# A CIN tower in float32 on one core: the form of the first chunk's paired loads, and the order and shape of the last matmuls

### Which function is being tuned?

```python
def _cin_forward(x, Ws, bs):            # x: (512, 32, 16)
    x0 = x; h = x; xs = []
    for i in range(3):                  # W0: 128x1024, W1 and W2: 128x2048
        z = (x0[:, :, None, :] * h[:, None, :, :]).reshape(B, F * G, E)
        y = relu(einsum('oc,bce->boe', Ws[i], z) + bs[i][None, :, None])
        x_keep, h = (y[:, :64], y[:, 64:]) if i != 2 else (y, y)
        xs.append(x_keep)
    return sum(concatenate(xs, axis=1), axis=2)          # (512, 256)
z = _cin_forward(e, ...)
h = concatenate([z, dense_ctx], axis=1)                  # (512, 272)
h = maximum(h @ W_top1 + b_top1, 0)                      # (512, 512)
h = maximum(h @ W_top2 + b_top2, 0)                      # (512, 256)
y = h @ W_top3                                           # (512, 1)
```

### Which lines change?

The sixteen loads of `x_pair` for chunk 0, each of one tile to all 128 partitions, become the eight loads of `load_pair`, each of four tiles to 64 partitions, and use its semaphores. The second weight load of `w_direct` is issued beside the first, ahead of the first gather's store, and no longer behind the sixteen loads. `BUSY` goes from 40 to 64. In the first dense layer the four matmuls with `dense_parts` are issued together, ahead of the products with `sum01`. The second half of the second dense layer's relu moves from ScalarE to VectorE. The last layer, sixteen instructions for eight matmuls of 128 weights columns (`hid2`) by 1 moving column, becomes two matmuls with the column of `W_top3` as weights and `hid2` as 512 moving columns, summed in one bank; its result is 1 partition by 512, where it was 128 by 4, and VectorE copies it once.

```diff
--- before.py
+++ after.py
@@ -19,7 +19,7 @@
 
 Z_SLOTS, PAIR_SLOTS, X_SLOTS = 5, 3, 4
 X0_LOADS, SMALL, TOPS = GROUP + 1, 2, COPIES + 2
-BUSY = 40
+BUSY = 64
 AHEAD = 3
 
 F32 = mybir.dt.float32
@@ -170,7 +170,7 @@
         dense_rows = sb("dense_rows", [P, BATCH // P, COPIES, EMBED])
         dense_high = sb("dense_high", [COPIES * EMBED, BATCH], F32R)
         dense_parts = sb("dense_parts", [COPIES * EMBED, BATCH], F32R)
-        result = sb("result", [P, BATCH // P])
+        result = sb("result", [1, BATCH])
 
         wt1_high = sb("wt1_high", [P, 2, N], F32R)
         wt1_low = sb("wt1_low", [P, 2, N], F32R)
@@ -203,7 +203,7 @@
         x_bank = psum("x_bank")
         spare = psum("spare")
         dense_bank = spare
-        out_bank = [acc[2], h1]
+        out_bank = acc[2]
         top_bank = [h1, h2[0], x_bank, spare]
         rep_bank, rot_bank = x_bank, [acc[1], acc[2], h2[0], h2[1]]
 
@@ -218,7 +218,6 @@
         first_here, sel_here, x0_here = sem("first_here"), sem("sel_here"), sem("x0_here")
         spread, first_copied = sem("spread"), sem("first_copied")
         x_stored = [sem("x_stored_even"), sem("x_stored_odd")]
-        first_pair_here = [sem(f"first_pair_here_{k}") for k in range(GROUPS)]
         xp_here = [[sem(f"xp_here_{b}_{k}") for k in range(GROUPS)] for b in range(2)]
         start_made, start_done = sem("start_made"), sem("start_done")
         z_made, first_made = sem("z_made"), sem("first_made")
@@ -230,10 +229,10 @@
         sum01_made, sum2_made = sem("sum01_made"), sem("sum2_made")
         top1_done, hid1_made, hid1_rounded, hid1_ready = (sem("top1_done"), sem("hid1_made"), sem("hid1_rounded"),
                                                           sem("hid1_ready"))
-        top2_done, hid2_ready, top3_done = sem("top2_done"), sem("hid2_ready"), sem("top3_done")
+        top2_done, hid2_act, hid2_dve, top3_done = sem("top2_done"), sem("hid2_act"), sem("hid2_dve"), sem("top3_done")
         top_rounded, top_split, sum_rounded, sum_split = (sem("top_rounded"), sem("top_split"), sem("sum_rounded"),
                                                           sem("sum_split"))
-        half_result, result_ready, out_stored = sem("half_result"), sem("result_ready"), sem("out_stored")
+        result_ready, out_stored = sem("result_ready"), sem("out_stored")
 
         def slot_of(pair):
             return pair.split % PAIR_SLOTS
@@ -266,7 +265,9 @@
             sp.dma_start(idx[:], idx_in).then_inc(idx_here, 16)
             sp.dma_start(row0[:], row0_in).then_inc(idx_here, 16)
             sp.dma_start(flat(w0), w0_in).then_inc(w0_here, 16)
-            sp.dma_start(flat(w_direct[:, 0:TILES]), w12_in[0]).then_inc(w12_here[0], 16)
+            for layer in range(2):
+                sp.dma_start(flat(w_direct[:, layer * TILES:(layer + 1) * TILES]), w12_in[layer]).then_inc(
+                    w12_here[layer], 16)
 
             def load_pair(c, k):
                 sp.wait_ge(x_stored[c % 2], 32 * (c // 2 + 1))
@@ -278,14 +279,9 @@
             sp.wait_ge(gather_done[0], 16 * GATHERS)
             sp.dma_start(x_first, gathered[:, 0].rearrange("p j e -> p (j e)")).then_inc(first_here, 16)
             store_x(sp, 0)
-            sp.wait_ge(x_stored[0], 32)
-            x = x_dram[0]
-            for t in range(TILES):
-                both = bass.AP(x.tensor, x.offset + t * N, [[ROT * N, 2], [0, HALF], [1, N]])
-                sp.dma_start(x_pair[:, 0, t, :], both).then_inc(first_pair_here[t // GROUP], 16)
-            sp.dma_start(flat(w_direct[:, TILES:2 * TILES]), w12_in[1]).then_inc(w12_here[1], 16)
-            for k in range(GROUPS):
-                load_pair(1, k)
+            for c in range(2):
+                for k in range(GROUPS):
+                    load_pair(c, k)
 
             for step in PLAN:
                 if step.layer == 1 and step.k == 0 and step.chunk + 2 < CHUNKS:
@@ -307,7 +303,7 @@
             for dst, src in tops:
                 sp.dma_start(dst, src).then_inc(top_here, 16)
             sp.wait_ge(result_ready, 1)
-            sp.dma_start(out.rearrange("(p m) o -> p (m o)", p=P), result[:]).then_inc(out_stored, 16)
+            sp.dma_start(out.rearrange("b o -> o b"), result[:]).then_inc(out_stored, 16)
             sp.wait_ge(out_stored, 16)
 
         @block.gpsimd
@@ -373,10 +369,7 @@
             def products(step):
                 chunk, k = step.chunk, step.k
                 if step.layer == 1:
-                    if chunk:
-                        dve.wait_ge(xp_here[chunk % 2][k], 32 * ((chunk + 1) // 2))
-                    else:
-                        dve.wait_ge(first_pair_here[k], 16 * GROUP)
+                    dve.wait_ge(xp_here[chunk % 2][k], 32 * (chunk // 2 + 1))
                 if k == 0:
                     dve.wait_ge(h_ready[step.layer - 1], chunk + 1)
                 h = h1 if step.layer == 1 else h2[chunk % 2]
@@ -442,11 +435,11 @@
             split_top(sum_rounded, 2, sum2[:], sum2_high, sum2_low, sum_split)
             for m in range(4):
                 split_top(hid1_rounded, m + 1, hid1[:, m, :], hid1_high[:, m, :], hid1_low[:, m, :], hid1_ready)
+            dve.wait_ge(top2_done, 2)
+            nc.vector.tensor_scalar(out=hid2[:, 1, :], in0=acc[1][:], scalar1=bt2[:, 1:2], scalar2=0.0,
+                                    op0=ALU.add, op1=ALU.max).then_inc(hid2_dve, 1)
             dve.wait_ge(top3_done, 1)
-            nc.vector.tensor_copy(result[:], out_bank[0][:, 0:BATCH // P]).then_inc(half_result, 1)
-            dve.wait_ge(half_result, 1)
-            nc.vector.tensor_tensor(result[:], out_bank[1][:, 0:BATCH // P], result[:],
-                                    ALU.add).then_inc(result_ready, 1)
+            nc.vector.tensor_copy(result[:], out_bank[0:1, :]).then_inc(result_ready, 1)
 
         @block.scalar
         def _(act):
@@ -544,9 +537,8 @@
                                      bias=bt1[:, m:m + 1]).then_inc(hid1_made, 1)
                 act.wait_ge(hid1_made, m + 1)
                 nc.scalar.activation(hid1_high[:, m, :], hid1[:, m, :], ACT.Copy).then_inc(hid1_rounded, 1)
-            for m in range(2):
-                act.wait_ge(top2_done, m + 1)
-                nc.scalar.activation(hid2[:, m, :], acc[m][:], ACT.Relu, bias=bt2[:, m:m + 1]).then_inc(hid2_ready, 1)
+            act.wait_ge(top2_done, 1)
+            nc.scalar.activation(hid2[:, 0, :], acc[0][:], ACT.Relu, bias=bt2[:, 0:1]).then_inc(hid2_act, 1)
 
         @block.tensor
         def _(pe):
@@ -628,10 +620,10 @@
             pe.wait_ge(dense_ready, 1)
             pe.wait_ge(top_split, 3)
             for m in range(4):
-                cols = slice(m * P, (m + 1) * P)
-                nc.tensor.matmul(top_bank[m][:], wd_parts[:, cols], dense_parts[:], start=True, stop=False)
-                three_products(top_bank[m], (wt1_high[:, 0], wt1_low[:, 0]), cols, (sum01_high, sum01_low),
-                               False, False)
+                nc.tensor.matmul(top_bank[m][:], wd_parts[:, m * P:(m + 1) * P], dense_parts[:], start=True, stop=False)
+            for m in range(4):
+                three_products(top_bank[m], (wt1_high[:, 0], wt1_low[:, 0]), slice(m * P, (m + 1) * P),
+                               (sum01_high, sum01_low), False, False)
             pe.wait_ge(sum_split, 1)
             for m in range(4):
                 three_products(top_bank[m], (wt1_high[:, 1], wt1_low[:, 1]), slice(m * P, (m + 1) * P),
@@ -646,12 +638,10 @@
                     if k == 3:
                         op.then_inc(top2_done, 1)
 
-            for k in range(2):
-                pe.wait_ge(hid2_ready, k + 1)
-                for m in range(4):
-                    rows = hid2[:, k, :].rearrange("p (b m) -> p m b", m=4)[:, m, :]
-                    op = nc.tensor.matmul(out_bank[k][:, m:m + 1], rows, wt3[:, k:k + 1], start=True, stop=True)
-            op.then_inc(top3_done, 1)
+            pe.wait_ge(hid2_act, 1)
+            nc.tensor.matmul(out_bank[0:1, :], wt3[:, 0:1], hid2[:, 0, :], start=True, stop=False)
+            pe.wait_ge(hid2_dve, 1)
+            nc.tensor.matmul(out_bank[0:1, :], wt3[:, 1:2], hid2[:, 1, :], start=False, stop=True).then_inc(top3_done, 1)
 
 
 def kernel(**inputs):
```

### What does the profiler show before the change?

One profiled execution on the slowest core, in us unless ns is written; L12 is line 12 of the kernel. 1 busy time (PEld: TensorE's weight loads), 2 busy tenths in 40 slices (PEclk: granted clock), 3 DMA queues, 4 the chain that ended last, 5 costly groups with the idle time before them and its releaser, 6 DMA issues.

```text
span 633.4 us, 3860 instructions
## 1 busy us (share of the span) xinstructions
PE 538.8 (85%) x1350; PEld 260.6 (41%) x1350; DVE 358.9 (57%) x212; ACT 136.4 (22%) x194; POOL 191.9 (30%) x162
## 2 busy tenths in 40 slices
PE   3804312479799999999999999999999999999998
PEld 3301100135345454545454544545454545454446
DVE  1201110176494949585767768594949494948531
ACT  1110000033312231313131314040413222220303
POOL 5760000044643435251616070707162020200000
PEclk9666656579899999999999999999999999999999
DMA  4341116939587879797979697879697877550200
GB/s 132 48 133 50 50 50 150 206 93 247 149 215 147 216 166 228 146 229 153 221 151 231 147 230 153 220 158 223 151 217 158 208 186 163 132 132 4 69 0 0
DMA packets 35170, 94.45 MB, mean 149 GB/s; under 512 B 7937, under 2 KB 15105, under 8 KB 27217
## 3 DMA queue, kind: packets, MB, share of 16 engines
q1 hardware_dynamic: 27984, 91.47, 60.2%
q0 software_dynamic: 4096, 1.06, 1.9%
q10 hardware_dynamic: 3072, 1.70, 1.0%
HBM read 92.04 MB, written 2.10 MB: 149 GB/s over the span
## 4 chain that ended last, share of the span: by engine, by line
PE 78%; SPq 12%; DMA 5%; ACT 1%; DVE 1%; POOL 1%; issue 1%; DVEq 0%
PE acc L567 69%; SPq L285 11%; PE acc L578 6%; DMA x_pair<-x_scratch 4%; POOL gathered L317 1%; DVE z L385 1%; PE acc L588 1%; PE acc L583 1%; ACT h L479 0%; DMA gathered<-in_table,rows_all 0%; DMA row<-in_row 0%; DMA x_scratch<-gathered 0%; PE acc L653 0%; PE h L653 0%; PE h L588 0%
## 5 line engine op out<-in xcount | busy, mean ns | idle before, releaser
L567 PE MATMUL acc<-z,w_direct 128*128 128x512 f32 x1024 | 459.1, 609 | 79.7 <-DVE z L385 74.3
L567 PEld LDWEIGHTS acc<-z,w_direct 128*128 128x128 f32 x1024 | 199.5, 196 | 330.1 <-issue 262.2
L385 DVE TENSOR_TENSOR z<-h,x_pair 128x2048 f32<-128x2048 f32 (+1 forms) x65 | 145.0, 2252 | 213.6 <-ACT h L479 129.5
L330 POOL TENSOR_TENSOR z_low<-z,z_high 128x1024 fp32r<-128x1024 f32 x30 | 70.2, 2362 | 320.4 <-ACT z_high L465 320.4
L317 POOL DMA_INDIRECT gathered<-in_table,rows_all x128 | 121.5, 949 | 40.5 <-issue 35.4
L385 DVE TENSOR_TENSOR z<-h_odd,x_pair 128x2048 f32<-128x2048 f32 x32 | 72.4, 2283 | 8.9 <-ACT h_odd L479 8.8
L385 DVE TENSOR_TENSOR z<-h_even,x_pair 128x2048 f32<-128x2048 f32 x32 | 72.2, 2281 | 8.0 <-ACT h_even L479 8.0
L479 ACT ACTIVATE h<-acc,columns 64x512 f32<-64x512 f32 x32 | 20.8, 652 | 224.4 <-PE acc L578 213.9
L465 ACT ACTIVATE z_high<-z 128x1024 fp32r<-128x1024 f32 x30 | 30.1, 1049 | 73.9 <-DVE z L370 73.9
L479 ACT ACTIVATE kept<-acc,columns 64x512 f32<-64x512 f32 (+1 forms) x48 | 32.8, 683 | 54.6 <-PE acc L567 53.8
L370 DVE TENSOR_TENSOR z<-x_rep,x_rot 128x2048 f32<-128x2048 f32 x15 | 34.2, 2281 | 0.0
(11 more groups left out here) (119 smaller groups left out, 121.7 us busy)
## 6 DMA issues: line engine op xcount, KB each, us to landing
x_pair<-x_scratch SPq DMA_DIRECT2D x120, 512.0 KB, 6.8
x_rot<-x_scratch SPq DMA_DIRECT2D x56, 256.0 KB, 5.2
x_pair<-x_scratch SPq DMA_DIRECT2D x16, 256.0 KB
x_rep<-x_scratch SPq DMA_DIRECT2D x14, 256.0 KB, 5.0
w_direct<-in_W SPq DMA_DIRECT2D x2, 1024.0 KB, 17.0
gathered<-in_table,rows_all POOLq DMA_INDIRECT x128, 6.0
x_scratch<-gathered SPq DMA_DIRECT2D x30, 64.0 KB, 9.4
x_rot<-x_scratch ACTq DMA_DIRECT2D x4, 256.0 KB, 4.5
```

The costliest lines, as they stand in the source:

```text
L330: nc.gpsimd.tensor_tensor(z_low[:, slot_of(pair)], products_of(pair), z_high[:, slot_of(pair)].bitcast(F32), ALU.subtract).then_inc(low_po ...
L385: nc.vector.tensor_tensor(z[:, step.group % Z_SLOTS, first:end], h[:].unsqueeze(1).to_broadcast([P, end - first, N]), x_pair[:, chunk % 2, ...
L567: op = nc.tensor.matmul(acc[pair.layer][:], w_direct[:, first + i], products_of(pair)[:, i], start=i == 0 and pair is OPENS[pair.layer, pa ...
```

### How long did it take before?

| What | us |
|---|---|
| median time | 634.18 |
| time of the profiled execution | 636.44 |
| its span | 633.4 |
| PE busy | 538.8 (85%) |
| VectorE busy | 358.9 (57%) |
| ScalarE busy | 136.4 (22%) |
| L285 (the first chunk's `x_pair`) in the chain that ended last | 11% of the span |
| first issue of L285; chunk 0's layer 0 output whole in `h` | 19.65; 33.1 |
| the `BUSY` transposes | 6.00, from 10.29 on |
| wait of VectorE's L385 for `x_pair` in the stretch 20 to 130 | 84.1 in 4 waits |

### What was expected?

The prediction took the sixteen first loads of x_pair to bound the kernel between about 20 and 118 us. Sum: 634.2 - 74.6 + 1.5 - 1.1 - 1.7 = 558, shaded to 557 us, range 551 to 565.

### What happened to the run time?

Faster: a run takes 9.9% less time than it did.

The changed kernel takes 571.93 us, the median of 4 runs (570.91 to 572.41), beside 634.64 us for the kernel before in the same session: a ratio of 0.901, 95% interval 0.8993 to 0.9026. The forecast was 557 us, 551 to 565.

What follows compares the result with a forecast made beforehand.

Steps and rivals of the forecast that it cites:

- The first loads bind the start: Between about 20 and 118 us: sixteen x_pair loads limit the kernel at 50 GB/s; load_pair's form moves 197.
- The groups are there as they are wanted, `h` at 33.1 is the limit, and TensorE reaches the steps behind chunk 0's layer 1 at 56: Chunk 0's start: its 4 MB take about 21 us from 19.65; TensorE gets there at 56, not 130.63, 74.6 us earlier.
- Behind that it is the limit as before: After chunk 0's layer 1: TensorE again limits the kernel as before, with 1.5 us set against the 74.6 us gain.
- 1.5 us for the loads of chunks 1 and 2 close behind: After chunk 0's loads: those of chunks 1 and 2 now queue close behind, costing 1.5 us.
- More transposes and their cost roughly cancel: At the start: 24 further transposes give more clock and a start up to 2 us later, which roughly cancel.
- The end: 1.1 us for the dense rows, 1.7 for the last layer: At the end: dense matmuls together save 1.1 us; last layer as four passes, less a longer copy, saves 1.7.
- The way to the other side: Pair loads crowd out stores and gathers, every chunk starts late, 75 us lost, near 636 us; slower given 0.01.

### Why was the prediction right in its direction and outside its range?

The change made the kernel 63 us faster, from 634.64 to 571.93 us, and the cause is the shape of the first chunk's loads: by themselves, in `load_pair`'s form, they bring it to 578.62 us. The changed end is worth 3.6 us more, and some 3 us are left for the earlier weight load. The forecast was 557, with 565 as the upper bound. Point by point:

**The first loads bind the start.** Right. VectorE waited 84.1 us for them between 20 and 130, and in the changed kernel 6.1. The forecast took the old form's rate, 50 GB/s at a DMA share of 0.13, and load_pair's 197 GB/s from the trace, and left open what in the form does it. It is the outermost dimension of length 2, not the size of the pieces: with each old load split into two, one for each 64 partitions, pieces still of 2 KB, the stretch from 20 to 40 ran at 214 GB/s. Nor is it the 128 partitions: in the kernel before, chunk 1's `x_rep` and `x_rot`, loads of the same size, pieces and partitions with an outermost dimension of 32, moved 154 GB/s between 38 and 46. The Trainium skill, "DMA: Bandwidth & Descriptors", section "Why a DMA increments its semaphore by 16 and not by 1", says that a transfer issued from these queues is dealt to the largest number of engines up to 16 that divides the slowest dimension of both patterns. By that rule a slowest dimension of 2 gets two engines; the trace agrees, with a share of 0.13, about 2 of 16.

**The groups are there as they are wanted, `h` at 33.1 is the limit, and TensorE reaches the steps behind chunk 0's layer 1 at 56.** It did at 52.62, so this term was 78.0 us where 74.6 was forecast. The size of the steps was off: with 40 transposes as before, TensorE took 13.97 us for the 32 instructions of that layer, 0.44 each at a granted clock of 0.99 to 1.00, where 17.7 was forecast from 0.55 each, taken from a stretch at 0.69. The limit was off too. The last product waited 3.72 us for its group of `x_pair`, which landed at 42.7 and not by 41, and not for `h`: with 40 transposes `h` came 3.6 us later, and TensorE was at the same place at 52.56. The two errors went opposite ways, so that the term came within 3.4 us is in part luck.

**"Behind that it is the limit as before", and 1.5 us for the loads of chunks 1 and 2 close behind.** This step failed. That term measured 18.2 us: the stretch from those steps to the dense layers grew from 482.3 to 500.5 us. One stall of TensorE, 16.86 us, is nearly all of it; 1.7 more went into the 24 instructions around it, more of which ran at the lower clock (0.50 from 69 to 80), and 0.4 came back behind them. The forecast put 1.5 us without a row to it, and did not follow the transfers that chunk 1's layer 0 waits for, `x_rep` and `x_rot`, which stand earlier in VectorE's order than chunk 1's `x_pair`. These pass through three steps in a row, gather, store, load. The gather was hardly later than before (store issued at 32.36 against 31.81). The store ran beside chunk 0's pairs in 8 KB pieces and took 10.57 us, where it took 5.6 before and 4.7 with the old loads in halves, of 2 KB pieces. The load ran beside chunk 1's pairs, 4 MB in 8 KB pieces. The last `x_rot` load took 22.88 us: its queue had about as many packets served as the other, 472 against 444 between 48 and 64, but of 1.8 KB against 6.7, so 22% of the bytes. Two runs show the contention to be the cause. With chunk 1's pairs held back until `x_rot` was there, it landed by 50.7 instead of 69 and the stall was gone. With only the pieces of chunk 1's pairs cut to 2 KB (one run), it landed at 60.5, the wait fell from 16.57 to 7.61 us, and the span by 8.3. The Trainium skill, "DMA: Bandwidth & Descriptors", section "Queues, rings and completion order", says that each engine takes turns between its queues packet by packet. The near equal counts of packets in the trace agree with that; with 2 KB pieces on both queues they were less equal, 576 against 851.

**This order alone did not give back all of it.** Holding the pairs back took off 7.5 us, not 16.9, as VectorE then waited 8.77 us for chunk 2's `x_rot`. Chunk 2's store lies behind chunk 1's 4 MB on its own queue, 16.6 us of wait for the sync queue. It did so in the changed kernel too, where chunk 2's `x_rep` was issued only 2.3 us earlier (71.36 against 73.64), so that this wait stood ready behind the first. The DMA engines were at a share of 0.91 from 55 to 73. Another way that a run points to is small pieces for the first chunk as well: the old loads in halves took 565.9 us, one run, with the old end. Less the 3.6 us of the end that would be about 562, an estimate; a kernel with both was not tried. It has a price of its own: chunk 0's fourth group was then waited for 8.68 us.

**More transposes and their cost roughly cancel.** Right in size: back at 40 the kernel took 571.62 us. The reason given was only half of it. They did raise the clock (1.00 from 20 to 30, against 0.50 with 40 of them) and brought `h` 3.6 us earlier (28.33 against 31.91 for the start of its relu), but the products that TensorE then needed waited for loads in both, the last of chunk 0's layer 1 for `x_pair` until 42, and chunk 1's layer 0 for `x_rot` until 69.0.

**The end: 1.1 us for the dense rows, 1.7 for the last layer.** Right: 1.2 and about 1.7 in the traces. The kernel before with the changed end alone took 630.83 us against 634.44, 2.4 to 4.9 us less.

**The way to the other side** named a near relation of this mechanism, stores and gathers crowded out by the pair loads so that every chunk starts late, but as one that would cost 75 us or nothing. The gathers were not crowded out, the store and above all the `x_rot` loads were, one chunk's start was late, and it cost 17. A crowding that runs out once a known number of bytes has moved should have had a price of its own in the sum.

### What carries over to other kernels?

When a load becomes four times as fast, price what runs beside it: follow the next chunk's chain of gather, store and load through the stretch that is now full, and look for the first product in the engine's order that needs it. When one wait is taken away, look at the same chain one chunk later, as its wait may stand right behind. Compare the size of the pieces of two transfers that run at the same time on two queues, as here the one with the small pieces got the smaller part of the bytes. A low DMA share beside a queue that is always busy is a question to the outermost dimension of the transfer.

### What did the runs show of the hardware?

- A load whose source pattern begins with a dimension of 2 ran at 50 GB/s, 13% of 16 engines; with each load split in two the stretch from 20 to 40 ran at 214 GB/s and 80%.
- Beside an equal number of 8 KB packets, a queue of 2 KB packets got 22% of 240 GB/s; beside 2 KB packets, 851 to its 576, it got 39% of 224.
- A 64 KB store took 10.57 us to land beside 8 KB pieces, at a DMA share of 1.04 from 20 to 40; 4.7 beside 2 KB pieces, at 0.80; and 5.6 beside the load that keeps two engines busy, at 0.40.
- Four float32r matmuls of 48 rows in a row took 0.43 us and then three times 0.23; a change from 48 to 128 rows made the three matmuls behind it 0.89 us instead of 0.70, and a 48-row matmul behind 128-row ones 0.42 instead of 0.23.
